# Expert blocks ordered by token group, and seven groups of tokens finished between the last blocks

### What does this kernel compute?

```python
# x: 4096 tokens (16 sequences of 256), 128 wide
x = x + layernorm(linear_attention(layernorm(x)))  # 16 heads of 8, causal: running sums of k v and of k
x = x + layernorm(moe(layernorm(x)))
# moe: new_gelu(x @ Wfc_s + bfc_s) @ Wproj_s + bproj_s            (shared, 128 -> 512 -> 128)
#    + the same shape for the 2 best of 8 experts per token, weighted by the renormed softmax
```

### What was edited?

Steps: the product of q and its weights (qn) is written to the PSUM bank bK, VectorE's Z products read it there, and ScalarE copies it to SBUF for GpSimd, which makes three of the eight Z products (two before); the last two of a step's eight scatters are issued in the next step; table loads of ScalarE are asked for ahead of their use. Blocks: the table goes by the token group of a block's first row, then by expert; COUNTED falls from six steps to five and EARLY from 17 blocks to 13; its arithmetic runs across 128 partitions among the last step's other work, and the first two blocks' rows are turned before the last shared layers end. End: results of groups 0 to 6 are loaded, gated and summed on VectorE, and four of these groups normed on ScalarE, between blocks 25 and 40; only group 7 still goes through TensorE's diagonal matrices. The diff is cut to its core.

```diff
-    COUNTED = NS - 2
+    COUNTED = NS - 3
...
-    CLOSED = 2 * NBUF + 3
-    CLOSES_AT = 3 * NBUF - 1
-    assert NE <= CLOSED + 1 <= CLOSES_AT <= EARLY
+    CLOSED = 2 * NBUF - 1
+    CLOSES_AT = 2 * NBUF + 1
+    assert NE // 2 <= CLOSED + 1 <= CLOSES_AT <= EARLY
+
+
+    LATE_SEGS = NS * NE + 1
+    READY = [max(EARLY + NE, 2 * STEP * (g + 1) // BLK + NE - 1) for g in range(NS)]
+    assert READY[NS - 1] == NB
+    Y_AFTER = {26: 0, 27: 1, 28: 2, 30: 3, 34: 4, 38: 5}
+    SHARED_FROM = 24
...
+            def load_weights(b, n):
+
                 who = sp.value_load(table[0:1, bass.ds(b, 1)], min_val=0, max_val=NE - 1)
-                at = sp.value_load(table[0:1, bass.ds(b + NB, 1)], min_val=0,
-                                   max_val=NE * LIST + (SPARE - 1) * BLK)
                 if from_on(b, NBUF):
                     sp.wait_ge(s["blk_yr"], b - NBUF + 1)
                     alone(sp)
+                if isinstance(b, int) and b == 0:
+                    sp.wait_ge(s["z0_ready"], NS)
+                    sp.wait_ge(s["z1_ready"], 2 * NS)
...
+                    load_rows(0, 0)
+                    load_rows(1, 1)
+                load_weights(b, n)
+                if not isinstance(b, int) or b > 1:
+                    load_rows(b, n)
...
+            def results_in(g):
+
+                results_written(READY[g])
+                if g >= NS // 2:
+                    sp.wait_ge(y_in[g % (NS // 2)], 16)
+                sp.dma_start(Y[:, g].rearrange("p t k d -> p t (k d)"),
                              results[2 * g * STEP:2 * (g + 1) * STEP, :]
-                             .rearrange("(t p k) d -> p t (k d)", p=P, k=2)).then_inc(y_in[g], 16)
-            for g in range(NS - 2):
-                store(sp, g, "fin_done", g + 1)
-            store(sp, NS - 1, "fin_last", 1)
-            store(sp, NS - 2, "fin_last", 2)
-            sp.wait_ge(s["out_stored"], 16 * NS)
+                             .rearrange("(t p k) d -> p t (k d)", p=P, k=2)).then_inc(y_in[g % (NS // 2)], 16)
+
+            def step(b, n, turn):
+
+                load_block(b, n, turn)
+                if b in Y_AFTER:
+                    results_in(Y_AFTER[b])
+
+            each_block(step)
+            store(sp, 0, "fin_last", 1)
+            results_in(NS - 2)
+            store(sp, 1, "fin_last", 2)
+            results_written(NB)
+            for j in range(TILES):
+                n = (NT - TILES + j) * P
+                sp.dma_start(Y[:, NS - 1, j].rearrange("p k d -> p (k d)"),
+                             results[2 * n:2 * (n + P), :].rearrange("(p k) d -> p (k d)", k=2)
+                             ).then_inc(y_part[j], 16)
+            store(sp, 2, "fin_last", 3)
+            store(sp, 3, "fin_last", 4)
+            store(sp, 6, "fin_last", 5)
+            store(sp, 4, "fin_last", 6)
+            store(sp, 5, "fin_last", 7)
...
+                if from_on(i, 3) and head:
+                    scatters(i - 1, before_next(i - 1), 2 * TILES)
                 if isinstance(i, int) and i == 0:
                     means_late()
+                if head and not (isinstance(i, int) and i == 1):
+                    last_pairs(i)
+                if not head:
+                    scatters(i - 1, before_next(i - 1), 2 * TILES)
                 if head:
-                    last_pairs(i)
-                if nxt and routed:
-                    route_chosen(i)
+                    pool.wait_ge(s["kv_sum"], 4 * i + 1)
+                    pool.wait_ge(s["qn_copied"], i + 1)
+                    if from_on(i, 1):
+                        pool.wait_ge(s["out_done"], i)
+                    g.tensor_tensor(Z[:, 0], KV[:, 0], qn[:], ALU.mult).then_inc(s["z0_ready"], 1)
...
                     g.tensor_tensor(Z[:, 1], KV[:, 1], qn[:], ALU.mult).then_inc(s["z1_ready"], 1)
+                if head and routed:
+                    route_placed(i)
+                if head:
+                    pool.wait_ge(s["kv_sum"], 4 * i + 2)
+                    g.tensor_tensor(Z[:, 2], KV[:, 2], qn[:], ALU.mult).then_inc(s["z1_ready"], 1)
                 if isinstance(i, int) and i == 0:
-                    fill_pads()
-                    rest_of_weights()
-                if nxt and routed:
-                    route_placed(i)
-                if tail and nxt:
+                    zeds_of_first()
+                if tail and head:
                     inv_std2(i)
...
-                    scatters(i, 0 if head else 1, 2 * TILES)
+                    scatters(i, 0 if head else 1, before_next(i) if head else 2 * TILES)
...
+            def copy_queries(st):
+
+                act.wait_ge(s["qn_ready"], st + 1)
+                if from_on(st, 1):
+                    act.wait_ge(s["z1_ready"], 2 * st)
+                if isinstance(st, int) and st == 1:
+                    act.wait_ge(s["z_ready"], 3)
+                a.activation(qn[:], bK[:], ACT.Copy).then_inc(s["qn_copied"], 1)
...
+                a.activation(warm[:], one8, ACT.Gelu_apprx_tanh)
...
+                if nxt and routed:
+                    a.activation(warm[:], one8, ACT.Exp)
...
+                if SHARED_FROM <= b < NB:
+                    act.wait_ge(s["blk_tp"], b + 1)
+                    act.wait_ge(s["blk_xhi"], b)
+                    a.activation(x_hi[n % 2][:], blk_t[n % 2], ACT.Copy).then_inc(s["blk_xhi"], 1)
+                if b > SHARED_FROM:
+                    m = (n - 1) % NBUF
+                    act.wait_ge(blk_scat[m], 32 * turn(1))
+                    a.activation(yrow[m][:], xb[m][:].bitcast(I32)[:, :, D:ROW], ACT.Copy)
...
+            def final_norm(g, tiles=range(TILES)):
+
+                m = g % 4
+                for j in tiles:
+                    ins = a.activation(SH[:, TILES * g + j], SH[:, TILES * g + j], ACT.Identity,
+                                       bias=shift[:, m, j:j + 1], scale=rstd[:, m, j:j + 1])
+                if TILES - 1 in tiles:
+                    ins.then_inc(s["fin_n"], 1)
+
+            NORM_AT = {32: (0, (0, 1)), 33: (0, (2, 3)), 34: (1, (0, 1)), 35: (1, (2, 3)), 37: (2, (0, 1)),
+                       38: (2, (2, 3)), 39: (3, (0, 1, 2, 3))}
...
+                    rows_turned(0, 0, lambda k: 0)
                     ranks(i)
                     for c in range(CH):
+                        if c == CH - 1:
+                            rows_turned(1, 1, lambda k: 0)
                         proj(i - 2, c)
...
+            def late_proj(c):
+
+                pe.wait_ge(s["gelu_done"], CH * (NS - 1) + c + 1)
                 for j in range(TILES):
-                    for n, piece in enumerate(PIECES):
-                        if piece[0] == TILES * g + j:
-                            pe.wait_ge(y_part[n], 16)
-                    for k in range(2):
-                        ins = t.matmul(fin_bank[g][:, j * D:(j + 1) * D], diag[:, TILES * g + j, k],
-                                       Y[g // PER_Y][:, g % PER_Y, j, k], start=False, stop=True,
-                                       skip_group_check=True)
-                ins.then_inc(s["fin_sum"], 1)
+                    t.matmul(late_y[j], hs[:, c, j * P:(j + 1) * P], w2s_sb[:, c], start=False, stop=True,
+                             skip_group_check=True)
 
             pe.wait_ge(s["blk_tr"], NB)
-            proj_bias(NS - 1)
+            pe.wait_ge(s["sh_read"], NS - 1)
+            for pair in range(2):
+                t.matmul(late_bank[pair][:, 0:2 * D].rearrange("p (t d) -> p t d", t=2), ones3[:],
+                         bias3[:, 1].unsqueeze(1).broadcast_to([P, 2, D]), start=True, stop=False,
+                         skip_group_check=True)
             for c in range(CH):
                 t.matmul(late_h[c][:], w1s_sb[:, c * P:(c + 1) * P], xt2[:], start=True, stop=True
                          ).then_inc(s["fc_done"], 1)
-            cleared(0)
             pe.wait_ge(s["blk_yr"], NB)
             for c in range(CH):
-                proj(NS - 1, c)
-            for g in ZEROED[1:]:
-                cleared(g)
-            pe.wait_ge(s["diag_ready"], NT)
-            for g in range(NS):
-                routed_in(g)
+                late_proj(c)
+            pe.wait_ge(s["diag_ready"], TILES)
+            for j in range(TILES):
+                pe.wait_ge(y_part[j], 16)
+                for k in range(2):
+                    ins = t.matmul(late_y[j], diag[:, j, k], Y[:, NS - 1, j, k], start=False,
+                                   stop=True, skip_group_check=True)
+                if j % 2:
+                    ins.then_inc(s["fin_sum"], 1)
...
-                first = 1 if part == 1 and isinstance(i, int) and i == NS - 1 else 2 * part
+                if part == 1:
+                    dve.wait_ge(s["qn_copied"], i + 1)
+                first = 2 * part if part > 1 else 3
                 n = 2 * part + 2 - first
                 v.tensor_tensor(Z[:, first:first + n], KV[:, first:first + n],
```

(197 more changed lines are left out.)

735 lines of the change are left out of this document (382 added, 353 removed).

### What does the profiler show before the change?

One profiled execution on the slowest core, in us unless ns is written; L12 is line 12 of the kernel. 1 busy time (PEld: TensorE's weight loads), 2 busy tenths in 40 slices (PEclk: granted clock), 3 DMA queues, 4 the chain that ended last, 5 costly groups with the idle time before them and its releaser, 6 DMA issues.

```text
span 403.5 us, 8812 instructions
## 1 busy us (share of the span) xinstructions
PE 349.1 (87%) x2614; PEld 307.3 (76%) x2614; DVE 295.2 (73%) x724; ACT 267.1 (66%) x673; POOL 280.3 (69%) x339
## 2 busy tenths in 40 slices
PE   7788579888798796988989489998999999999980
PEld 2447269677596774958868489998999999997880
DVE  5699898997999989989895256865556566662293
ACT  5787357786977869867646388655666666664672
POOL 6784795679788797887776747777666666666051
PEclk9889969999899999998999699999999999999995
DMA  7757963272571505225003877999897888821874
GB/s 202 201 154 204 188 184 112 68 199 78 158 181 61 150 24 158 76 64 149 24 21 94 265 246 219 261 262 272 258 317 245 250 249 243 252 76 52 275 224 127
DMA packets 53493, 69.03 MB, mean 171 GB/s; under 512 B 6349, under 2 KB 37370, under 8 KB 53466
## 3 DMA queue, kind: packets, MB, share of 16 engines
q1 hardware_dynamic: 48628, 59.11, 52.4%
q0 software_dynamic: 4544, 9.35, 6.7%
q10 hardware_dynamic: 294, 0.26, 0.3%
HBM read 40.06 MB, written 18.15 MB: 144 GB/s over the span
## 4 chain that ended last, share of the span: by engine, by line
PE 40%; POOL 17%; ACT 10%; issue 9%; DVE 8%; DMA 7%; SPq 7%; ACTq 0%; POOLq 0%; DVEq 0%
POOL expert_lists L607 8%; PE bO L1350 6%; PE bO L1150 6%; PE bS L1350 5%; PE bA L1121 3%; DMA xb<-expert_lists 3%; DVE KV L1505 3%; ACT shared L787 2%; POOL rstd L540 2%; PE bV L1325 2%; PE bV L1326 2%; PE bV L1327 2%; POOL expert_results L706 1%; DMA KV<-expert_results 1%; SPq L429 1%
## 5 line engine op out<-in xcount | busy, mean ns | idle before, releaser
L706 POOL DMA_INDIRECT expert_results<-yb,yrow x78 | 84.0, 1077 | 41.3 <-DVE yb L1815 25.3
L607 POOL DMA_INDIRECT expert_lists<-rows,pos x64 | 67.3, 1051 | 21.0 <-issue 21.0
L1150 PEld LDWEIGHTS bO<-wout_rot,Z 128*128 128x128 f32 x512 | 66.4, 206 | 12.4 <-POOL Z L678 4.7
L1150 PE MATMUL bO<-wout_rot,Z 128*128 128x128 f32 x512 | 68.5, 291 | 7.6 <-POOL Z L678 3.7
L1505 DVE TENSOR_TENSOR_SCAN KV<-bS,KV 128x1024 f32<-128x1024 bf16 x32 | 71.9, 2265 | 1.1 <-POOL KV L631 1.1
L1807 DVE COPY yrow<-xb 128x2 int32<-128x2 int32 x39 | 10.1, 259 | 44.6 <-PE bO L1350 24.8
L980 ACT ACTIVATE hs<-bV,KV 128x256 f32<-128x256 f32 x56 | 22.0, 479 | 20.4 <-PE bV L1327 20.4
L1121 PE MATMUL bA<-w2s_sb,hs 128*128 128x128 f32 x256 | 32.4, 277 | 0.0
L1121 PEld LDWEIGHTS bA<-w2s_sb,hs 128*128 128x128 f32 x256 | 30.3, 192 | 0.4 <-issue 0.3
L1515 DVE TENSOR_TENSOR Z<-KV,shared 128x1024 f32<-128x1024 f32 (+1 forms) x24 | 29.7, 1291 | 0.0
L1350 PE MATMUL bO<-KV,hs 128*128 128x128 f32 x232 | 28.8, 276 | 0.0
(11 more groups left out here) (362 smaller groups left out, 1026.7 us busy)
## 6 DMA issues: line engine op xcount, KB each, us to landing
KV<-packed_weights SPq DMA_DIRECT2D x21, 578.0 KB, 4.4
Z<-packed_weights SPq DMA_DIRECT2D x18, 578.0 KB, 4.7
xb<-expert_lists SPq DMA_DIRECT2D x39, 129.0 KB
vr<-vr SPq DMA_DIRECT2D x16, 224.0 KB, 2.5
vr<-vr SPq DMA_DIRECT2D x16, 192.0 KB, 2.6
vr<-vr SPq DMA_DIRECT2D x16, 160.0 KB, 2.4
vr<-vr SPq DMA_DIRECT2D x16, 128.0 KB
packed_weights<-in_L_ffn_Wfc SPq DMA_DIRECT2D x8, 256.0 KB
```

The costliest lines, as they stand in the source:

```text
L607: g.indirect_dma_start(out=lists, out_offset=bass.IndirectOffsetOnAxis(ap=pos[:, m:m + 1], axis=0), in_=rows[:, m // TILES, m % TILES, :], ...
L706: g.indirect_dma_start(out=results, out_offset=bass.IndirectOffsetOnAxis(ap=yrow[n][:, c], axis=0), in_=yb[n][:, c, :], in_offset=None).th ...
L1150: ins = t.matmul(bO[:, j * D:(j + 1) * D], Z[:, d, j * P:(j + 1) * P], wout_rot[:, d], start=False, stop=True, skip_group_check=True)
```

### What were the times without the change?

| what | value |
|---|---|
| median of 3 runs | 401.92 us (401.61 to 402.51) |
| the profiled execution | 405.33 us, its span 403.5 us |
| TensorE, VectorE, GpSimd, ScalarE busy | 349.1, 295.2, 280.3, 267.1 us |
| the same piece of the chain, GpSimd's power of a step | 144.87 and 170.08 us |
| the same piece of the chain, a block's second layer | 320.64 and 324.06 us |
| granted clock of TensorE, 224 to 230 us | 0.53 |
| DMA share, 320 to 350 us, then 350 to 364 us | 0.83, 0.37 |

### What did the forecast say?

Summed by stage, with VectorE limiting the changed steps and TensorE the blocks: 402 - 6 (steps) - 2 (start) - 9 (passage) - 16 (end) + 3 (late blocks) = 372 us, range 362 to 385.

### Did it help?

New time over old: 0.9265, so faster.

The changed kernel takes 372.83 us (median of 4 runs, 371.1 to 374.83) against 402.22 us (4 runs, 401.61 to 403.88): the ratio is 0.9265, 95% interval 0.9206 to 0.9324. Its profiled span is 373.1 us against 403.5 us. One execution of the run in which VectorE reads qn from SBUF (389.35 us) was in a slower state and is left out of its median and range.

A forecast was written before the change was run, and what follows sets the result against it.

The forecast's parts named there:

- The end: After the last block: with one group left, one scatter's landing, a small load, one norm and one store remain; about 16 us less.
- The price among the late blocks: Late blocks: VectorE and ScalarE come to about 3.3 to 3.6 us per block, 3 MB more is loaded; 3 us added.
- The passage: From steps to blocks: five steps' tokens suffice, table made in the last step, rows already turned; about 9 us less.
- The steps: Steps: GpSimd's 25.2 us cycle falls to 24 us, 1.2 us less in five steps, 6 us.
- 2 us at the start: Start of the kernel: the earlier table load and the reordered first step give about 2 us.
- That GpSimd would get its time back when VectorE's products read a PSUM operand: Steps: Z products reading qn from a PSUM bank leave GpSimd alone; about 2.5 us back per step.
- That VectorE would then limit the step: Steps: VectorE, with some 23 us of work a step, replaces GpSimd as the limit, at 24 us a step.

### Why the total was right, and which of its steps were not

The kernel went from 402.22 to 372.83 us, and 372 us had been forecast. The main cause is that the results of seven of the eight token groups are loaded, six of them fully summed and four of them normed, while TensorE works through the last blocks. Behind the last block's results the span ran 34.8 us before and 14.9 us after: 19.9 of the 30.4 us between the two profiled executions. With the sums and norms of six groups put after the last block the kernel took 391.4 us and this end 36.1 us, as long as the old one, so taking TensorE's products out of the end is worth nothing by itself. With the loads of seven groups' results put behind all blocks too it took 399.8 us. That is 27 us above the change, but not 27 us of its gain over the kernel before: VectorE needs 3.5 us a group where the old end took 2.0 us, so this end was 43.7 us long, 9 us longer than the old one. That the loads can come early only because the blocks are ordered by token group is argued from which blocks hold a group's tokens; no run put the old order back.

That the total was met within 1 us is partly luck, since misses of both signs cancel: the end gave 3.9 us and the steps with the start 1.0 us more than forecast, the passage 3.5 us and the blocks 1.0 us less.

**The end, forecast as 16 us less.** Right in mechanism, too small by 4 us: it became 19.9 us less. The tail has the parts that were named, one scatter's landing, one small load, one norm and one store, and one more in front: GpSimd issues the last scatter only 2.5 us after the last results. It lands in 2.2 us, the load takes 2.2 us up to TensorE's start on it, the sums and the norm 4.7 us up to the last addition, and that addition and the store 3.2 us. The forecast gave only the total, so which part was oversized stays open.

**The price among the late blocks, forecast as 3 us from full VectorE and ScalarE queues.** The sum was near, the cause was not. The queues were not full: from 320 to 349 us VectorE was busy for 23.1 and ScalarE for 24.4 of 29 us, 2.7 and 2.9 us per block instead of the 3.3 to 3.6 us forecast. The blocks as a whole take 4.0 us more, but from 321 us to 349 us, with sums, moments and norms among them, results come every 3.42 us, the pace of the blocks without them. The work beside the blocks costs under 2 us (with it moved away the blocks took 135.3 instead of 137.1 us), 0.8 us of it in one gap of 4.20 us that ends at 321.62 us. The largest loss, 4.0 us, comes from a block's rows near 250 us, requested 10.2 us before they are used, in a stretch with a DMA share of 0.99 (240 to 255 us): TensorE waits 2.06 us for them and then works at a granted clock of 0.67 on average for 5.25 us. With the sums moved away the same gap was still 7.26 us instead of 7.46 us, so the hidden work doesn't cause it. That this share comes from lists being closed beside weights and rows is what the order of the transfers suggests; no run took the closings away.

**The passage, forecast as 9 us less.** It is 5.5 us less up to the first block's results. The named wait matters: when only the wait for the sixth step's scatters was put back, TensorE waited 8.16 us for the first rows and the kernel took 383.1 us, 10.3 us more. But the first results then came 22.9 us after the last step's first norm, where the kernel before took 17.9 us, so that run doesn't tell how much of the 5.5 us the wait alone is; the early table and the rows turned ahead were not tried by themselves. What I missed is that the first blocks stay ragged: the second block's results come 7.26 us after the first's (5.72 us in the kernel before), in a stretch in which ScalarE, GpSimd and VectorE still work on the last step's norms and routing.

**The steps, forecast as 1.2 us less in each of five, and 2 us at the start.** The sum of 8 us is near the 9.0 us measured, but it is put in the wrong place and its limit is wrong. Up to the first norm nothing was gained (0.5 us more, within the spread of the runs). The two steps after it gave 6.0 us, the five later ones 3.5 us, 0.6 us each in the steady ones (25.2 to 24.6 us). That GpSimd would get its time back when VectorE's products read a PSUM operand was right, and so was its size, 2.5 us a step (GpSimd's second norm of a step takes 1.9 us instead of 4.4 us). With that operand put back in SBUF, GpSimd's four-column operations took up to 1.33 us again and the kernel 385.3 us, 12.5 us more. The first two steps took 49.6 instead of 44.8 us there, so this operand accounts for 4.8 of their 6.0 us, and VectorE's own Z products took 34.3 instead of 21.7 us in all, which the forecast had left out. The third Z product on GpSimd, the two scatters moved on and the reordered first step were not tried by themselves. That VectorE would then limit the step was wrong: it idles for 1.37 us in front of ScalarE's copy of the logits. ScalarE loads its Gelu table (1.28 us) ahead of that copy; I had counted this early load as a gain, and taking it out alone made the kernel 5.6 us faster (367.2 us), with the steady steps 0.8 us shorter.

The Trainium skill, page "SBUF — State Buffer", section "SBUF: two separate sides", says that VectorE and GpSimd share one pair of ports, which a VectorE operation with two SBUF inputs holds for its whole length, and a GpSimd operation that reads SBUF must wait. The traces agree: in the run with two SBUF inputs of VectorE, two small operations of GpSimd in a row end 1.17 us apart (106.27 and 107.44 us), the length of one multiply, and with one input in PSUM such an operation takes 0.20 us.

The Trainium skill, page "ScalarE: Activation LUTs", section "What ACT_TABLE_LOAD costs", gives 1283 ns for the load, which agrees with the 1.28 us here, and 1380 ns for a drain beside it. Here the first gelu after a load that began at 108.74 us starts at 110.04 us, 1.30 us later, so no such drain lies between them; ScalarE's copy ahead of the load ended at 108.72 us, so none lies in front of it either. The measurement decides: this load cost 1.30 us in all (108.74 to 110.04 us).

### What carries over to other kernels?

When an end cannot start before the last of many independent pieces, look for an order in which parts of the output are complete earlier, and check that the engines that idle beside the limiting one have room: here 3.5 us of VectorE per group, spread over about two blocks of 3.42 us each, cost under 2 us for six groups, but left behind the blocks they made the end as long as the old one. When two engines slow each other, changing where one operand lives can be worth more than moving work between them. An early table load is only early if no result that others wait for stands behind it in that engine's order.

### What did the runs show of the hardware?

A VectorE multiply of 128x1024 fp32 takes about the same with its second operand in PSUM (1.17 us, 2.34 us for two) as in SBUF with only short GpSimd operations beside it (1.16 us, 3.48 us for three in the kernel before). Beside a longer GpSimd operation the SBUF operand costs VectorE time as well: two such multiplies took 3.38 us where a GpSimd product of 1.25 us had begun 0.10 us before them (at 103.87 us), and over the whole run one took 1.74 us on average instead of 1.21 us. After a wait of TensorE of 8.16 us that ended at 216.98 us, its granted clock was 0.60 of full speed on average from 215 to 225 us and 0.50, the lower of its two levels (1.2 of 2.4 GHz), from 217 to 220 us; in the change as it is, without that wait, it was 1.00 from 205 to 225 us.
